# Convolution in column tiles from rows shifted in SBUF, norm one image ahead on ScalarE, and all sixteen value sums on TensorE

**Profile.** How to read it: one execution, slowest core, us unless ns; L and a number is a source line. 1 busy time by engine, 2 the same in 40 slices (tenths; PEclk the granted TensorE clock), 3 DMA queues, 4 the chain that set the end, 5 groups by cost and what they waited for, 6 DMA issues and landing times.

```text
span 540.6 us, 7538 instructions; the slowest of 8 cores (530.5 to 540.6 us)
## 1 busy us (share of the span) xinstructions
PE 429.8 (80%) x2545; PEld 312.8 (58%) x2545; DVE 376.0 (70%) x855; ACT 239.7 (44%) x494; POOL 162.5 (30%) x206
## 2 busy tenths in 40 slices
PE   3379899989898898899987879977528473885997
PEld 3243346459675666576775668877513162453896
DVE  4899735756486577867759888979377887873432
ACT  3445541143155356778666113142247690661331
POOL 5110111512024200532551975769411161000100
PEclk9656869788869699999997979999876867767799
DMA  5400004654856624550045358263005300600000
GB/s 131 104 5 1 0 0 129 209 171 144 270 172 207 180 68 129 148 149 3 2 127 148 123 159 285 82 212 133 0 1 160 74 0 5 173 0 2 0 2 16
DMA packets 36146, 52.97 MB, mean 98 GB/s; under 512 B 6374, under 2 KB 32060, under 8 KB 35084
## 3 DMA queue, kind: packets, MB, share of 16 engines
q1 hardware_dynamic: 34108, 48.95, 30.8%
q10 hardware_dynamic: 2000, 3.54, 2.1%
HBM read 37.42 MB, written 12.44 MB: 92 GB/s over the span
## 4 chain that ended last, share of the span: by engine, by line
PE 46%; DVE 23%; SPq 8%; POOL 7%; ACT 6%; issue 5%; DMA 4%; ACTq 0%; DVEq 0%; POOLq 0%
PE ps L1208 6%; PE ps L1283 4%; PE ps L1223 4%; PE ps L1554 3%; SPq L614 3%; PE ps L1544 3%; PE ps L1266 3%; PE ps L1049 2%; DVE arena L2510 2%; PE ps L1148 2%; PE ps L1306 2%; SPq L602 2%; SPq L626 2%; PE ps L1019 2%; PE ps L988 1%
## 5 line engine op out<-in xcount | busy, mean ns | idle before, releaser
L2007 DVE TENSOR_REDUCE nmx<-ps 128x2 f32<-128x512 f32 x96 | 63.3, 679 | 31.5 <-PE ps L988 31.1
L1578 ACT ACTIVATE arena<-ps 128x512 f32<-128x512 f32 x96 | 56.0, 588 | 51.4 <-PE ps L1006 50.8
L988 PE MATMUL ps<-k_slot,q_slot 112*128 112x256 f32 x192 | 46.8, 334 | 3.2 <-ACT arena L1714 1.9
L1006 PE MATMUL ps<-q_slot,k_slot 114*128 114x256 f32 x192 | 45.7, 324 | 3.8 <-DMA q_slot<-nmx_rows 2.9
L988 PEld LDWEIGHTS ps<-k_slot,q_slot 112*128 112x128 f32 x192 | 33.4, 213 | 12.2 <-issue 4.7
L888 POOL TENSOR_TENSOR arena<-arena 96x256 f32<-96x256 f32 x30 | 22.7, 790 | 54.1 <-ACT arena L1759 54.1
L1208 PE MATMUL ps<-arena,wqkv 96*96 96x512 f32 x64 | 37.1, 739 | 2.1 <-ACT arena L1649 2.1
L1006 PEld LDWEIGHTS ps<-q_slot,k_slot 114*128 114x128 f32 x192 | 32.4, 208 | 9.7 <-ACT arena L1578 4.8
L2371 DVE TENSOR_TENSOR arena<-arena 128x1728 f32<-128x1728 f32 x16 | 34.1, 2151 | 0.0
L1019 PE MATMUL ps<-arena 128*17 128x256 f32 x384 | 27.1, 402 | 0.0
L1759 ACT ACTIVATE arena<-arena,dw_sb 96x256 f32<-96x256 f32 x60 | 26.6, 498 | 0.3 <-POOL arena L895 0.3
(11 more groups left out here) (356 smaller groups left out, 1049.2 us busy)
## 6 DMA issues: line engine op xcount, KB each, us to landing
arena<-v_rows SPq DMA_DIRECT2D x16, 864.0 KB, 6.2
q_slot<-scr_q_top SPq DMA_DIRECT2D x12, 192.0 KB, 4.4
k_slot<-scr_k_top SPq DMA_DIRECT2D x12, 192.0 KB, 3.7
arena<-in_L_ffn_w_dram SPq DMA_DIRECT2D x1, 2304.0 KB, 13.1
q_slot<-arena SPq DMA_DIRECT2D x18, 96.0 KB, 2.7
res<-in_x_dram SPq DMA_DIRECT2D x4, 384.0 KB, 6.7
v_rows<-arena SPq DMA_DIRECT2D x8, 192.0 KB, 2.0
arena<-in_L_ffn_w_dram SPq DMA_DIRECT2D x1, 1536.0 KB, 8.2
```

The costliest lines, as they stand in the source:

```text
L988: last = nc.tensor.matmul(ps[:, SCORE_BANKS[j % 3], st * S:(st + 1) * S], q[0:-2, st * P:(st + 1) * P], k[0:-2, :], start=True, stop=True)
L1006: last = nc.tensor.matmul(ps[:, 2 + i % 2, tt * S:(tt + 1) * S], k[:, tt * P:(tt + 1) * P], q[:, :], start=True, stop=True)
L1578: nc.scalar.activation(probs[:, i % 8, :], ps[:, 2 + i % 2, :], ACT.Exp).then_inc(a.p_ready, 1)
L2007: vec.tensor_reduce(mine, ps[:, SCORE_BANKS[j % 3], :].rearrange("p (t s) -> p t s", s=S), AX, ALU.max, negate=True).then_inc(a.mx_ready, 1)
```

**Starting point.**

- time, median of 3: 540.44 us (537.12 to 541.37)
- span of the profiled execution, slowest core: 540.6 us
- spans of the 8 cores: 530.5 to 540.6 us
- TensorE busy: 429.8 us (80%)
- VectorE busy: 376.0 us (70%)
- ScalarE busy: 239.7 us (44%)
- GpSimd busy: 162.5 us (30%)

**Reference program.**

```python
def _sdconv(query, dw_w, pw_w, pw_b, ak_w, ak_b, pt_w, pt_b):     # H = 12 heads, IPG = 16, K = 9 taps, PAD = 4
    b, l, d = query.shape
    x = query.transpose(0, 2, 1)
    dw = jax.lax.conv_general_dilated(x, dw_w, window_strides=(1,), padding=[(PAD, PAD)], feature_group_count=d,
                                      dimension_numbers=('NCH', 'OIH', 'NCH'))
    dwg = dw.reshape(b, H, IPG, l)
    pw = jnp.einsum('bhil,hoi->bhol', dwg, pw_w).reshape(b, d, l) + pw_b[None, :, None]
    conv_attn = pw.transpose(0, 2, 1) * query
    ca = conv_attn.reshape(b, l, H, IPG)
    kern = jnp.einsum('blhi,hki->blhk', ca, ak_w) + ak_b.reshape(H, K)
    w = jax.nn.softmax(kern, axis=-1)
    v = query @ pt_w.T + pt_b
    vp = jnp.pad(v, ((0, 0), (PAD, PAD), (0, 0)))
    win = vp[:, jnp.arange(l)[:, None] + jnp.arange(K)[None, :]]
    winh = win.reshape(b, l, K, H, IPG)
    return jnp.einsum('blkhd,blhk->blhd', winh, w).reshape(b, l, d)

t = t + _L2_attn_ref(_ln_t(t), ...)     # then: t + _L2_ffn_ref(_ln_t(t), ...), and so on
```

**Patch.** Each 32 channels of an image's normed, transposed query are copied by DMA within SBUF into four groups of 32 partitions, each shifted by one more token (`shifted`, two buffers). A matmul then contracts 4 taps of 32 channels at once over 128 partitions and gives 32 output channels; three of them (column tiles) lie side by side in the output's 96 partitions, and three steps cover nine taps. This serves all eight images. The combined weights `conv_w` are made once by GpSimd from replicated weights, which TensorE places with 24 small matmuls; the tap products on ScalarE, their sums on GpSimd and VectorE's merged weights go. The norm of an image moves from VectorE to ScalarE and one image (12 steps) earlier. Every half's window is summed by TensorE with the identity, and ScalarE copies each image's sum back; the sums of VectorE and GpSimd go. SyncE issues 12 column loads for each image. The order in SLIDING and the hooked steps change with it.

```diff
-    SPREAD, SPREAD_BATCHES = 6, 5
+    SHIFTS, QUAD = 4, 32
+    TAP_AT = (0, 4, 5)
...
-    ADDS = 6
...
-        pw_t = sb("pw_t", [CH, KC, CH])
-        merged = sb("merged", [CH, KC, KW - SPREAD, CH])
-        dw_sb = sb("dw_sb", [CH, KC, KW])
+        pw_rep = sb("pw_rep", [P, C // QUAD, QUAD])
+        conv_w = sb("conv_w", [P, len(TAP_AT), C // QUAD, QUAD])
+        dw_rep = sb("dw_rep", [P, C // QUAD, KW])
...
-        taps = view(at, CH, [KC, SPREAD, S])
-        qpad = view(at + KC * SPREAD * S, CH + 1, [KC, NB, SP_])
-        catt = view(at + KC * SPREAD * S + SW, CH + 1, [KC, TOK])
+        SHIFTED = SP_ - SHIFTS + 1
+        XS = C // QUAD * SP_
+        shifted = [view(at + i * XS, P, [C // QUAD, SP_]) for i in range(2)]
+        qpad = view(at + 2 * XS, CH + 1, [KC, NB, SP_])
+        catt = view(at + 2 * XS + SW, CH + 1, [KC, TOK])
 
...
+        cols_loaded = [sem(f"cols_loaded{i}") for i in range(2)]
...
-        TAPS_AT = 45
-        NORM_AT, TURN_AT = (42, 54, 66, 78, 90, 98, 104), (43, 55, 67, 79, 91, 101)
-        POINT_AT, GATE_AT = (64, 76, 88, 100, 109), (65, 77, 89, 101)
-        PART_AT = (107,)
-        TAP_ADDS = KC * SPREAD // 2 + 2 * KC
+        NORM_AT, TURN_AT = (31, 43, 55, 67, 79, 91, 103), (32, 44, 56, 68, 80, 92, 104)
+        POINT_AT, GATE_AT = (52, 64, 76, 88, 92, 104), (53, 65, 77, 89, 94, 106)
 
         LAST_STEP = NB * NH + TAIL
-        KERN_AT, MAXIMA_AT, EXPONENTS_AT, WEIGHTS_AT = (85, 103), (86, 105), (87, 106), (89, 108)
+        KERN_AT, MAXIMA_AT, EXPONENTS_AT, WEIGHTS_AT = (85, 91, 107), (86, 93, 108), (87, 94, 109), (88, 95, 110)
         VALUES_AT = (84, 87, 92, 98)
-        HALVES_AT = (92, 95, 101, 104)
-        MERGE_AT = (90,)
...
+        HALVES_AT, SUMS_AT = (92, 96, 101, 104), (97, 98, 103, 106)
+        CONV_BANK, KERN_BANK, VALUES_BANK, FINAL_BANK = {4: 7, 5: 7, 6: 4, 7: 7}, 0, 1, 6
+
+        SLIDING = [("stats", 7), ("slide", 4), ("finish", 0), ("point", 6), ("norm", 7), ("values", 4), ("gate", 6), ("turn", 7), ("sum", 4),
+                   ("slide", 5), ("values", 5), ("finish", 1), ("sum", 5), ("slide", 6), ("range", 2), ("round", 2), ("sum", 6),
+                   ("values", 6), ("slide", 7), ("finish", 2), ("sum", 7), ("point", 7), ("slide", 8), ("gate", 7), ("values", 7),
+                   ("kernels", 3), ("sum", 8), ("slide", 9), ("maxima", 3), ("exponents", 3), ("sum", 9), ("weights", 3), ("range", 1),
+                   ("final_norm", 0), ("finish", 3), ("final_norm", 1), ("final", 0), ("slide", 10), ("final", 1), ("sum", 10), ("slide", 11),
+                   ("final_norm", 2), ("sum", 11), ("final_norm", 3), ("finish", 4), ("extremes", 0), ("extremes", 1), ("slide", 12),
+                   ("final", 2), ("final", 3), ("sum", 12), ("slide", 13), ("final_norm", 4), ("sum", 13), ("extremes", 2), ("extremes", 3),
+                   ("finish", 5), ("slide", 14), ("slide", 15), ("final", 4), ("sum", 14), ("extremes", 4), ("finish", 6), ("final_norm", 5),
+                   ("final", 5), ("sum", 15), ("quantise", 0), ("final_norm", 6), ("extremes", 5), ("finish", 7), ("final", 6), ("turned", 0),
+                   ("final_norm", 7), ("final", 7), ("extremes", 6), ("extremes", 7), ("copy", 0)]
...
-        loads.append((dw_sb[:, :, :], A["L2_attn_dw_w"].rearrange("(k p) a n -> p k (a n)", p=CH)))
+        for n in range(SHIFTS):
+            loads.append((dw_rep[n * QUAD:(n + 1) * QUAD, :, 0:KW - n],
+                          dap("L2_attn_dw_w", n, [[KW, QUAD], [QUAD * KW, C // QUAD], [1, KW - n]])))
...
+            def load_columns(b):
+
+                sp.wait_ge(ln2.ut_ready, ln2.first + b + 3)
+                after(sp, sp_conv, b - 1)
+                for n in range(SHIFTS):
+                    for t in range(CH // QUAD):
+                        sp.dma_start(shifted[b % 2][n * QUAD:(n + 1) * QUAD, :, :].rearrange("p (k t) s -> p t k s", k=KC)[:, t, :, 0:SHIFTED],
+                                     qpad[t * QUAD:(t + 1) * QUAD, :, b, n:n + SHIFTED]).then_inc(cols_loaded[b % 2], 16)
+
             sp.wait_ge(rest_stored, 16 * 4)
             for b in range(3, NB):
                 sp.wait_ge(att.st_ready, NH * (b - 2))
                 load_parts(sp, b, k_slot[b % 3], K_PARTS)
                 load_parts(sp, b, q_slot[b % 3], Q_PARTS)
                 load_parts(sp, b, q_slot[b % 3], REL_PARTS, 3)
+                if b > 3:
+                    load_columns(b - 4)
+            load_columns(NB - 4)
...
-                elif st:
-                    sp.wait_ge(sp_added, adds(b - 2) + 2)
-                elif b - 2 < SUMMED:
-                    sp.wait_ge(sp_sum, b)
                 else:
-                    sp.wait_ge(sp_summed, b - 1 - SUMMED)
+                    sp.wait_ge(sp_summed, half - 3)
...
-                    for half in order:
+                    for half in (2 * b - 2, 2 * b - 1):
                         load_windows(half)
+                if b in (1, 3, 4):
+                    load_columns((1, 3, 4).index(b) + NB - 3)
...
-            for kc in range(KC):
-                for k in range(SPREAD, KW):
-                    pool.tensor_scalar(merged[:, kc, k - SPREAD, :], pw_t[:, kc, :], dw_sb[:, kc, k:k + 1], None, ALU.mult)
+            pool.wait_ge(prep_ready, N_PREP)
+            for g, k in enumerate(TAP_AT[:2]):
+                step(pool.tensor_tensor(conv_w[:, g, :, :], pw_rep[:, :, :], dw_rep[:, :, k:k + 1].to_broadcast([P, C // QUAD, QUAD]), ALU.mult))
+            step(pool.memset(conv_w[:, 2, :, :], 0.0))
+            last_quad = slice(P - QUAD, P)
+            step(pool.tensor_tensor(conv_w[last_quad, 2, :, :], pw_rep[last_quad, :, :],
+                                    dw_rep[last_quad, :, TAP_AT[2]:TAP_AT[2] + 1].to_broadcast([QUAD, C // QUAD, QUAD]), ALU.mult))
...
-                pool.tensor_tensor(rstd[:, tiles], veps[:, tiles], negh[:, 0:2], ALU.pow).then_inc(ln2.rstd_ready, 1)
+                step(pool.tensor_tensor(rstd[:, tiles], veps[:, tiles], negh[:, 0:2], ALU.pow))
+                for t in (2 * b, 2 * b + 1):
+                    last = pool.tensor_scalar(bnst[:, t, 1:2], mv[:, t, 0:1], rstd[:, t:t + 1], -1.0, ALU.mult, ALU.mult)
+                last.then_inc(ln2.rstd_ready, 1)
...
-            def add_taps(b):
-
-                pool.wait_ge(sp_taps, b + 1)
-                half, wide = SPREAD // 2, KC * SPREAD // 2
-                for kc in range(KC):
-                    for n in range(half):
...
-            def sum_values(half):
-
-                b = half // 2
-                if half % 2 == 0:
-                    return
-                first, second = (res[:, 2 * b + st, :] for st in range(2))
-                window, n = windows[half % 4], adds(b)
-                pool.wait_ge(sp_used, used(half))
-                pool.wait_ge(sp_added, n)
-                pool.tensor_tensor(gsum, window[:, 0:4, :], window[:, 4:8, :], ALU.add).then_inc(sp_added, 1)
...
+            for b in range(2, NB - 1):
+                norm_power(b)
...
+            for u in range(C // QUAD):
+                kc, t = divmod(u, CH // QUAD)
+                mine = slice(t * QUAD, (t + 1) * QUAD)
+                for n in range(SHIFTS):
+                    last = nc.tensor.matmul(ps[n * QUAD:(n + 1) * QUAD, REP_BANK, u * QUAD:(u + 1) * QUAD],
+                                            pw_blk[:, kc, :, :].rearrange("p n d -> p (n d)")[:, mine], ident[0:CH, mine],
+                                            start=True, stop=True, tile_position=(0, n * QUAD))
+            last.then_inc(front_tr, 1)
...
-            def pointwise(b):
+            def convolve(b):
 
 
                 pe.wait_ge(sp_ones, 1)
-                pe.wait_ge(sp_depth, TAP_ADDS * (b + 1))
-                if b in CONV_BANK:
+                pe.wait_ge(cols_loaded[b % 2], 16 * SHIFTS * (CH // QUAD) * (b // 2 + 1))
+                if b not in CONV_BANK:
+                    pe.wait_ge(att.added, b + 3)
+                    pe.wait_ge(ln2.ut_ready, ln2.first + b + 4)
+                elif CONV_BANK[b] == 4:
+                    pe.wait_ge(att.o_copied, 3 * NB)
+                else:
                     pe.wait_ge(att.mx_ready, NB * NH)
-                else:
-                    pe.wait_ge(att.added, b + 4)
-                    pe.wait_ge(ln2.ut_ready, ln2.first + b + 4)
+                    pe.wait_ge(sp_ca, min(b, 6))
                 for kc in range(KC):
-                    bank = ps[0:CH, CONV_BANK.get(b, 6), kc * S:(kc + 1) * S]
-                    for k in range(SPREAD, KW):
-                        nc.tensor.matmul(bank, merged[:, kc, k - SPREAD, :], qpad[0:CH, kc, b, k:k + S], start=k == SPREAD, stop=False)
-                    last = nc.tensor.matmul(bank, pw_t[:, kc, :], catt[0:CH, kc, b * S:(b + 1) * S], start=False, stop=True)
+                    for g, at in enumerate(TAP_AT):
+                        for t in range(CH // QUAD):
+                            u = kc * CH // QUAD + t
```

(128 more changed lines are left out.)

18 lines of the change are left out of this document (3 added, 15 removed).

**Outcome.** Change in run time: +1.0%.

The changed kernel takes 546.51 us (median of 8 runs), the kernel before 540.89 us beside it: a ratio of 1.0101, 95% interval 1.0056 to 1.0145. The forecast was 536 us, 0.8% faster.

The account below looks back on a forecast made before the run. TensorE was taken to bound the tail: 87.7 - 14.3 + 32.6 = 106 us of work, some 4 us back by clock, 8 us idle, so still 110 us. With some 4 us gained in the attention: 536 us, range 526 to 549.

Parts of the forecast that it names:

- the rival: Tail keeps its waits, twelve column loads costing SyncE 7 us per image: 549 us; slower by over 1% given 0.26.
- the attention gains 4 us: Attention: some 4 us gained from shorter convolutions and the relief of ScalarE and VectorE.
- the relief of ScalarE and VectorE: Attention: less work on these two engines, counted with the shorter convolutions as a gain of some 4 us.
- The step about the tail: From mid-attention on: the tail still takes 110 us, the gain off GpSimd being spent on TensorE.
- what GpSimd gave back: Tail: GpSimd's sums vanish, and the gain from this is spent on TensorE's added sums.
- the likeliest case: Whole kernel: 536 us, with the tail at 110 us and 8 us of TensorE idle left in it.
- the fullest engine: From 285 to 395 us: TensorE is busiest, 87.7 of 110 us, its idle set by VectorE or GpSimd.
- The prices of single pieces: TensorE: a column-tile convolution 3.0 us against 7.78 before; a window sum 2.93 us, 3.26 us with its residual.
- The sum of TensorE's work: Tail: 87.7 - 14.3 + 32.6 = 106 us of 110; about 4 us come back from a higher clock.
- taken off 14.3: Tail: convolutions of images 5, 6 and 7 save 4.8 us each, 14.3 us in all.

**Why the prediction was wrong.**

**The main cause.** The change makes SyncE issue twelve loads within SBUF for each image, at 0.60 us each. They hold its in-order queue for 7.6 to 8.7 us per image, and the loads that the attention and the window sums need stand behind them. With the same bytes moved by five loads the kernel took 533.9 us, that is 0.988 (0.982 to 0.994) of the kernel before, where the change as made is at 1.010 (1.006 to 1.015). So the seven extra issues per image cost some 12 us, more than the loss; without them the change would have gained. (Those five loads put rows in wrong places: they show the price of the issues and are no version of the kernel.) One load per image took 535.3 us, so the bytes are no part of it.

**The forecast and its sign.** I forecast 536 us, 0.8% faster, and measured 546.5, 1.0% slower. The slower kernel that I named as the rival, at 549 us, had the right cause, twelve issues of SyncE of about 0.58 us each. But it put the whole loss behind the attention, where 110 us were to become some 120. That stretch did not lengthen against the kernel before; what lengthened was the attention. That 549 lies near the 546.5 measured is partly luck.

**The step that failed: the attention gains 4 us.** It lost 5: the median core went from 146.1 to 151.0 us. I counted the 7 us of issue only against the window loads and the convolution, and didn't ask what else stands in that queue in the attention. There ten loads of 0.6 us for the next image's queries and keys (slot loads) go out per image, and the twelve column loads come between two images' slot loads. The wait of TensorE's matmuls for slots rose from 0.9 to 5.2 us in the median core. With five loads for images 0 to 4 alone it fell to 1.9 us, the attention to 147.6 us and the kernel by 4.6 us. Even with five loads for all images the attention (146.2 us) was only level with before, so the relief of ScalarE and VectorE brought no gain there. The traces point to one reason, which no run isolated: the norm moved behind ScalarE's exponentials, and TensorE waits for it ahead of the transposition, 7.5 us in five waits from 180 to 285 us on the slowest core, where it waited 4.7 us for VectorE's norm before.

**The step about the tail was half right.** I forecast that the sums added to TensorE would use up what GpSimd gave back, so that the stretch would stay at 110 us. From the last transposed score product to the last sum it went from 99.0 to 97.0 us. But that is the balance of a gain and a wait I had left out of the likeliest case. The column loads of images 5 to 7 stand ahead of the stores of values and the window loads; with five loads for these images alone the summing took 91.9 us and the kernel 6.9 us less. VectorE's wait for windows went from nothing to 18.2 us and fell to 12.2 us in that run.

**A reading that was wrong.** I called TensorE the fullest engine from 285 us on. The same rows have VectorE busy for 14.80 of 15 and 73.67 of 95 us, together 88.5 of 110 against TensorE's 87.7. I had TensorE held back by VectorE or GpSimd; what directly ended its waits on that core was ScalarE (14.0 us, for normed rows and for copies of the attention's output) more than VectorE (6.2 us). In the changed kernel VectorE's share of that stretch fell to 66.7 us and TensorE's rose to 96.2.

**The prices of single pieces were right.** A convolution in column tiles took 2.72 us (x36 in the chain of waits) against 3.0 forecast and 7.78 before. The Trainium skill has up to four times for tiles of 32 columns in TensorEngine Tiling (Array Packing), section Theoretical Speedup; the trace fits it for the three tiles in use here: 18 products of 256 columns took 7.78 us one after another and 2.72 us in three tiles side by side, 2.86 times less. A window sum took 2.93 us and its residual product 0.33 us, as forecast.

**The sum of TensorE's work was too high.** The granted clock did rise, from 0.78 to 1.00 between 285 and 300 us and from 0.93 to 0.96 between 300 and 395 us. TensorE was busy for 96.2 us of those 110, 10 us less than the 106 I had summed up. The larger part of this is the convolutions: they took 11.9 us of the stretch instead of 33.6, 21.7 us less where I had taken off 14.3, among other things because that of image 3, which began at 299 us before, now ends at 285.8 us (the slowest core of each trace). The rest I did not take apart. Leaving out ten of the added sums but for one product each shortened the kernel by 7.1 us, though the products were worth 26 us in the trace. Their price on the path stays open, as the granted clock fell from 0.96 to 0.86 between 300 and 395 us in that run. So the added sums cost something as well, but that was in my sum; the wait for the queue was not.

**Moving the loads to the idle engine did not help much.** With the twelve loads issued by GpSimd the kernel took 543.4 us, 1.006 of the kernel before. The slot wait was down to 1.4 us, but ScalarE's 8 KB load of the maxima rows made TensorE's matmuls wait 7.2 us in the median core instead of 2.1. In DMA: Bandwidth & Descriptors, section Issuing engines are not separate DMA queues, the Trainium skill says that a second issuing engine saves only the sequencer's time to initiate a DMA, "which is usually small relative to the DMA itself". Here it was 0.60 us of issue for loads that landed in 2.3 us, and twelve in a row made it the main cost.

**What to carry to other kernels.**

Before adding many small DMAs to an engine's queue, list what else that engine issues in the same stretch and when it is needed. Here twelve loads per image instead of five cost nothing as bytes and some 12 us as a queue. Price the issues in every stage that the queue serves, not only where the new loads are used. When the rows show the wait that would turn the sign, it belongs in the sum and not in the rival.

**What was not expected of the hardware.**

- With twelve 65 KB loads per image issued by GpSimd the wait of TensorE's matmuls for an 8 KB load of ScalarE rose from 2.1 to 7.2 us in the median core, and single loads took 7.6 us; with the same loads from SyncE the wait was no longer than before the change (2.8 us). Why is open: the issuing engine changed, and with it the time, since GpSimd's loads run beside SyncE's slot loads and no longer ahead of them.
- Taking window products off TensorE lowered its clock. With 160 of the 288 left out, the granted clock from 300 to 395 us was 0.86 instead of 0.96, a remaining product took 385 ns on average instead of 339, and TensorE's busy time fell by 16 us and not by 26.
